# An overflow table in 14 operations, spread over the experts, and an earlier turning back of rows

**Profiler page.** How to read it: one execution, slowest core, us unless ns; L and a number is a source line. 1 busy time by engine, 2 the same in 40 slices (tenths; PEclk the granted TensorE clock), 3 DMA queues, 4 the chain that set the end, 5 groups by cost and what they waited for, 6 DMA issues and landing times.

```text
span 128.7 us, 1694 instructions
## 1 busy us (share of the span) xinstructions
PE 92.1 (72%) x495; PEld 70.8 (55%) x495; DVE 67.4 (52%) x237; ACT 50.0 (39%) x131; POOL 49.5 (38%) x68
## 2 busy tenths in 40 slices
PE   6999978487949472999899994577099999830000
PEld 2355865372646451699799993446089899420000
DVE  4770679687975404289176640338762742310062
ACT  4026678568931110242254861153024355330000
POOL 7377003403878786000000478526006252774000
PEclk9999999975699859599999999779856999995555
DMA  3979999940111121273000011101021101111474
GB/s 103 233 266 428 428 395 337 366 173 5 62 41 62 41 67 48 65 224 103 0 0 0 23 31 46 46 0 35 11 58 40 31 20 31 31 33 51 94 273 122
DMA packets 7593, 14.23 MB, mean 111 GB/s; under 512 B 1168, under 2 KB 5520, under 8 KB 6816
## 3 DMA queue, kind: packets, MB, share of 16 engines
q1 hardware_dynamic: 5440, 11.02, 25.1%
q0 software_dynamic: 1312, 2.31, 6.0%
q10 hardware_dynamic: 832, 0.79, 1.8%
HBM read 10.08 MB, written 4.03 MB: 110 GB/s over the span
## 4 chain that ended last, share of the span: by engine, by line
PE 30%; issue 24%; DVE 17%; another core or an unknown queue 11%; DMA 7%; ACT 4%; SPq 3%; POOL 1%; DVEq 0%; ACTq 0%; POOLq 0%
PE bank L992 5%; DMA ctxT_sb<-in_ctxT 4%; PE bank L971 4%; PE bank L969 4%; PE bank L970 3%; DMA w_sb<-parts 3%; DVE onehot L651 2%; PE bank L861 2%; PE bank L880 2%; PE bank L1002 1%; PE bank L821 1%; PE bank L828 1%; PE bank L854 1%; DVE x L809 1%
## 5 line engine op out<-in xcount | busy, mean ns | idle before, releaser
L969 PE MATMUL bank<-xgT,w_hi 128*128 128x288 f32 x64 | 25.1, 393 | 9.2 <-DVE kT L758 4.9
L477 ACT ACTIVATE xn<-bank 128x288 f32<-128x288 f32 x32 | 13.1, 408 | 33.8 <-PE bank L971 13.4
L359 POOL DMA_INDIRECT parts<-qT,xg x12 | 10.9, 909 | 35.4 <-ACT qT L491 32.6
L758 DVE TENSOR_TENSOR kT<-bank,xn 128x288 f32<-128x288 f32 x24 | 10.9, 456 | 24.1 <-issue 7.0
L969 PEld LDWEIGHTS bank<-xgT,w_hi 128*128 128x128 f32 x64 | 12.9, 201 | 13.6 <-DVE kT L758 5.6
L970 PE MATMUL bank<-xgT,w_lo 128*128 128x288 f32 x64 | 19.8, 310 | 0.0
L971 PE MATMUL bank<-xgT,w_hi 128*128 128x288 f32 x64 | 19.8, 309 | 0.0
L352 POOL DMA_INDIRECT expert_rows<-tok,slot x16 | 15.7, 983 | 9.6 <-DVE slot L637 5.0
L992 PE MATMUL bank<-kT,w_sb 128*128 128x288 f32 x48 | 18.0, 464 | 0.0
L359 POOL DMA_INDIRECT parts<-x_sb,xg x12 | 10.9, 907 | 8.4 <-ACT x_sb L491 5.7
L910 PE MATMUL bank<-ones 128*128 128x512 bf16 x34 | 13.1, 550 | 1.1 <-DVE ones L540 1.1
(11 more groups left out here) (152 smaller groups left out, 144.4 us busy)
## 6 DMA issues: line engine op xcount, KB each, us to landing
w_sb<-in_w1T SPq DMA_DIRECT2D x2, 1024.0 KB, 10.3
w_sb<-in_w3T SPq DMA_DIRECT2D x2, 1024.0 KB, 13.7
w_sb<-in_w2T SPq DMA_DIRECT2D x2, 1024.0 KB, 18.3
expert_rows<-xg SPq DMA_DIRECT2D x1, 1170.0 KB, 18.5
xg<-expert_rows SPq DMA_DIRECT2D x8, 146.2 KB, 3.0
x_sb<-in_x SPq DMA_DIRECT2D x2, 256.0 KB, 3.1
w_sb<-parts SPq DMA_DIRECT2D x2, 256.0 KB, 4.1
w_sb<-parts ACTq DMA_DIRECT2D x2, 256.0 KB, 4.5
```

Source lines behind the costliest of these rows:

```text
L359: nc.gpsimd.indirect_dma_start(parts[:, :], bass.IndirectOffsetOnAxis(ap=xg[:, e, k, D:D + 1].bitcast(U32), axis=0), y_sb[e % NY][0:L, k * ...
L477: nc.scalar.activation(sil[j % 2], ps_a[j % 2][:, 0:CAP], ACT.Silu).then_inc(s_sil, 1)
L758: dve_.tensor_tensor(hT[j % HC], ps_b[j % 2][:, 0:CAP], sil[j % 2], ALU.mult).then_inc(s_hid, 1)
L969: mm(ps[:, 0:CAP], w_hi[k][:, at], xT[:, 1, :], start=True, stop=False)
```

**Old kernel.**

| | before |
|---|---|
| time, median of 3 runs | 130.55 us (129.69 to 133.77) |
| profiled execution, its own time | 130.5 us |
| its span in the trace | 128.7 us |
| TensorE matmuls busy | 92.1 us (72%) |
| VectorE busy | 67.4 us (52%) |
| ScalarE busy | 50.0 us (39%) |
| GpSimd busy | 49.5 us (38%) |
| experts, first product to last | 38.1 to 111.4 us |

**Task.**

```python
x = x + attention(layernorm(x), ctx, ctx, Wq, bq, Wk, bk, Wv, bv)
xt = layernorm(x).reshape(-1, 128)
top_vals, top_idx = jax.lax.top_k(xt @ gate_w.T, 2)
top_w = jax.nn.softmax(top_vals, axis=-1)
combine = jnp.einsum('tke,tk->te', jax.nn.one_hot(top_idx, 8), top_w)
h = jax.nn.silu(jnp.einsum('td,ehd->eth', xt, w1)) * jnp.einsum('td,ehd->eth', xt, w3)
ye = jnp.einsum('eth,edh->etd', h, w2)
x = x + jnp.einsum('te,etd->td', combine, ye).reshape(x.shape)
```

**Change tried.** The overflow table is computed from differences of neighbouring flags in 14 operations, and its pieces are put behind the fourth chunks of the experts 1 to 4 and behind the third and fourth chunks of experts 5 and 6 (counted from 0); before, most of it stood in one piece behind expert 4. The copy of the counts moves to the third chunk of expert 0. Two constants for it are made by GpSimd at the start. On TensorE the last `down` of an expert comes in the first chunk of the next instead of the second, and `turn_out` in the second instead of the third; ScalarE's copies of the output move with them, `copy_yT` now ahead of the second chunk's SiLU.

```diff
--- before.py
+++ after.py
...
@@ -128,21 +130,18 @@
         ov_n = sb("ov_n", [P, E])
         ov_end = sb("ov_end", [P, E])
         ov_total = sb("ov_total", [P, 1], I32)
-        ov_passed = sb("ov_passed", [P, NOV, E])
-        ov_before = sb("ov_before", [P, NOV, E])
-        ov_expert = sb("ov_expert", [P, NOV])
-        ov_first = sb("ov_first", [P, NOV])
-        ov_k = sb("ov_k", [P, NOV])
+        ov_first = sb("ov_first", [P, E])
+
+        ov_passed = sb("ov_passed", [P, NOV, E + 1])
         ov_is = sb("ov_is", [P, NOV, E])
-        ov_isn = sb("ov_isn", [P, NOV, E])
-        ov_cnt = sb("ov_cnt", [P, NOV])
-        ov_left = sb("ov_left", [P, NOV])
-        ov_colf = sb("ov_colf", [P, NOV])
-        ov_valid = sb("ov_valid", [P, NOV, HC])
+
+        ov_of = sb("ov_of", [P, 3, E])
+        ov_prod = sb("ov_prod", [P, 3, NOV, E])
+        ov_sum = sb("ov_sum", [P, 3, NOV])
+        ov_lack = sb("ov_lack", [P, NOV])
         ov_spare = sb("ov_spare", [P, NOV, HC])
         ov_mask = sb("ov_mask", [P, NOV, HC], I32)
         ov_keep = sb("ov_keep", [P, NOV, HC])
-        ov_rowf = sb("ov_rowf", [P, NOV])
         ov_row = sb("ov_row", [P, NOV, HC], I32)
         ov_col = sb("ov_col", [P, NOV, HC], I32)
 
@@ -325,7 +324,7 @@
             rsqrt(0, 0)
             rsqrt(0, 1)
             for t, pattern, b, m in ((iota_e[:, :], [[1, E]], 0, 0), (iota_ov[:, :], [[1, NOV]], 0, 0),
-                                     (iota_step[:, :], [[P, OVT]], CAP, 0), (lane[:, :], [[0, 1]], 0, 1),
+                                     (iota_step[:, :], [[P, NOV]], CAP, 0), (lane[:, :], [[0, 1]], 0, 1),
                                      (spare_id[:, :], [[0, 1]], K2 * TOK + E * CAP, 1), (iota_hc[:, :], [[P, HC]], 0, 0),
                                      (col_row[:, :, :], [[1, KT], [KT, L]], 0, 0),
                                      (tok[:, 0, :, D].bitcast(I32), [[K2, B]], 0, K2 * B),
@@ -334,6 +333,8 @@
             pool.wait_ge(s_const, 12)
             nc.gpsimd.tensor_scalar(region[:, :], iota_e[:, :], REG / P, AHEAD / P, ALU.mult,
                                     ALU.add).then_inc(s_const, 1)
+            nc.gpsimd.tensor_scalar(minus_lane[:, :], lane[:, :], -1.0, None, ALU.mult).then_inc(s_const, 1)
+            nc.gpsimd.tensor_copy(spare[:, :], spare_id[:, :]).then_inc(s_const, 1)
             pool.wait_ge(s_bv, 16)
             for g in range(G):
                 pool.wait_ge(s_xn, (g + 1) * TG)
@@ -508,15 +509,15 @@
             copy_xgT(0)
             for e in range(E):
                 for c in range(HC):
-                    silu(HC * e + c)
                     if c == 1 and e:
                         copy_yT(e - 1)
+                    silu(HC * e + c)
+                    if c == 1 and 0 < e <= KP:
+                        raw_rows(e - 1)
+                    if c == 1 and e > KP:
+                        copy_rows(e - 1)
                     if c == 2 and e + 1 < E and e + 1 >= KP:
                         copy_xgT(e + 1)
-                    if c == 2 and 0 < e <= KP:
-                        raw_rows(e - 1)
-                    if c == 2 and e > KP:
-                        copy_rows(e - 1)
                     if c == 3 and e + 1 < KP:
                         copy_xgT(e + 1)
                     if e == KP and c > 0:
@@ -697,51 +698,56 @@
 
                 return t[:, :].unsqueeze(2).broadcast_to([P, NOV, HC])
 
+            def tokens_of_each():
+                link(dve_.tensor_copy(count[:, :], ps_rank[1][:, TG * E:(TG + 1) * E]))
+
+
+
             def overflow_count():
-
-                link(dve_.tensor_copy(count[:, :], ps_rank[1][:, TG * E:(TG + 1) * E]))
                 link(dve_.tensor_tensor(ov_over[:, :, :], count[:, :].unsqueeze(2).broadcast_to([P, E, OVT]),
-                                        iota_step[:, :].unsqueeze(1).broadcast_to([P, E, OVT]), ALU.is_gt))
+                                        iota_step[:, 0:OVT].unsqueeze(1).broadcast_to([P, E, OVT]), ALU.is_gt))
                 link(dve_.tensor_reduce(ov_n[:, :], ov_over[:, :, :], AX.X, ALU.add))
                 link(dve_.tensor_tensor_scan(ov_end[:, :], ov_n[:, :], zeros8[:, :], 0.0, ALU.add, ALU.add))
+
+            def overflow_experts():
                 dve_.tensor_scalar(ov_total[:, :], ov_end[:, E - 1:E], float(HC), None, ALU.mult).then_inc(s_ovtot, 1)
-
-            def overflow_table():
-
-
-                link(dve_.tensor_tensor(ov_passed[:, :, :], ov_end[:, :].unsqueeze(1).broadcast_to([P, NOV, E]),
+                link(dve_.tensor_tensor(ov_first[:, :], ov_end[:, :], ov_n[:, :], ALU.subtract))
+                dve_.scalar_tensor_tensor(out=ov_of[:, 0, :], in0=ov_first[:, :], scalar=float(P), in1=count[:, :],
+                                          op0=ALU.mult, op1=ALU.add)
+                dve_.scalar_tensor_tensor(out=ov_of[:, 1, :], in0=iota_e[:, :], scalar=float(REG), in1=count[:, :],
+                                          op0=ALU.mult, op1=ALU.add)
+                link(dve_.tensor_scalar(ov_of[:, 2, :], iota_e[:, :], float(H), None, ALU.mult))
+
+            def overflow_passed():
+                dve_.memset(ov_passed[:, :, 0:1], 1.0)
+                link(dve_.tensor_tensor(ov_passed[:, :, 1:], ov_end[:, :].unsqueeze(1).broadcast_to([P, NOV, E]),
                                         iota_ov[:, :].unsqueeze(2).broadcast_to([P, NOV, E]), ALU.is_le))
-                link(dve_.tensor_reduce(ov_expert[:, :], ov_passed[:, :, :], AX.X, ALU.add))
-                link(dve_.tensor_tensor(ov_before[:, :, :], ov_passed[:, :, :],
-                                        ov_n[:, :].unsqueeze(1).broadcast_to([P, NOV, E]), ALU.mult))
-                link(dve_.tensor_reduce(ov_first[:, :], ov_before[:, :, :], AX.X, ALU.add))
-                link(dve_.tensor_tensor(ov_k[:, :], iota_ov[:, :], ov_first[:, :], ALU.subtract))
-                link(dve_.tensor_tensor(ov_is[:, :, :], iota_e[:, :].unsqueeze(1).broadcast_to([P, NOV, E]),
-                                        ov_expert[:, :].unsqueeze(2).broadcast_to([P, NOV, E]), ALU.is_equal))
-                link(dve_.tensor_tensor(ov_isn[:, :, :], ov_is[:, :, :],
-                                        count[:, :].unsqueeze(1).broadcast_to([P, NOV, E]), ALU.mult))
-                link(dve_.tensor_reduce(ov_cnt[:, :], ov_isn[:, :, :], AX.X, ALU.add))
-                link(dve_.scalar_tensor_tensor(out=ov_left[:, :], in0=ov_k[:, :], scalar=float(-P), in1=ov_cnt[:, :],
-                                               op0=ALU.mult, op1=ALU.add))
-                link(dve_.tensor_scalar(ov_left[:, :], ov_left[:, :], float(-CAP), None, ALU.add))
-                every_lane = lane[:, :].unsqueeze(2).broadcast_to([P, NOV, HC])
-                link(dve_.tensor_tensor(ov_valid[:, :, :], each(ov_left), every_lane, ALU.is_gt))
-                link(dve_.tensor_scalar(ov_mask[:, :, :], ov_valid[:, :, :], -1.0, None, ALU.mult))
-                link(dve_.tensor_scalar(ov_keep[:, :, :], iota_hc[:, :].unsqueeze(1).broadcast_to([P, NOV, HC]), 0.0,
-                                        None, ALU.is_gt))
-                link(dve_.tensor_tensor(ov_spare[:, :, :], each(ov_left), every_lane, ALU.is_le))
-                link(dve_.tensor_tensor(ov_spare[:, :, :], ov_spare[:, :, :],
-                                        spare_id[:, :].unsqueeze(2).broadcast_to([P, NOV, HC]), ALU.mult))
-                link(dve_.tensor_scalar(ov_expert[:, :], ov_expert[:, :], float(E - 1), None, ALU.min))
-                link(dve_.tensor_scalar(ov_rowf[:, :], ov_expert[:, :], float(REG), float(CAP), ALU.mult, ALU.add))
-                link(dve_.tensor_scalar(ov_colf[:, :], ov_expert[:, :], float(H), None, ALU.mult))
-                link(dve_.tensor_scalar(ov_k[:, :], ov_k[:, :], float(OVT - 1), float(P), ALU.min, ALU.mult))
-                link(dve_.tensor_tensor(ov_col[:, :, :], each(ov_colf),
-                                        iota_hc[:, :].unsqueeze(1).broadcast_to([P, NOV, HC]), ALU.add))
-                link(dve_.tensor_tensor(ov_rowf[:, :], ov_k[:, :], ov_rowf[:, :], ALU.add))
-
-                link(dve_.scalar_tensor_tensor(out=ov_row[:, :, :], in0=each(ov_left), scalar=0.0, in1=each(ov_rowf),
-                                               op0=ALU.is_gt, op1=ALU.mult))
+                link(dve_.tensor_tensor(ov_is[:, :, :], ov_passed[:, :, 0:E], ov_passed[:, :, 1:], ALU.subtract))
+
+            def overflow_sums():
+                link(dve_.tensor_tensor(ov_prod[:, :, :, :], ov_is[:, :, :].unsqueeze(1).broadcast_to([P, 3, NOV, E]),
+                                        ov_of[:, :, :].unsqueeze(2).broadcast_to([P, 3, NOV, E]), ALU.mult))
+                link(dve_.tensor_reduce(ov_sum[:, :, :], ov_prod[:, :, :, :], AX.X, ALU.add))
+
+            def overflow_lack():
+
+                link(dve_.tensor_tensor(ov_lack[:, :], iota_step[:, :], ov_sum[:, 0, :], ALU.subtract))
+
+            def overflow_lanes():
+                dve.wait_ge(s_const, 15)
```

(48 more changed lines are left out.)

**Effect.** The edit cost 1.7% of the run time.

The changed kernel took 132.48 us (median of 10 runs, 130.94 to 134.06) against 130.66 us of the kernel before (10 runs, 128.65 to 133.77): a ratio of 1.0167, 95% interval 1.0097 to 1.0238. The change made it 1.8 us slower by the medians. Some executions of every kernel here take over 1.5% longer than its others; the medians take in all, the ratios only the faster ones.

The account below looks back on a forecast made before the run. TensorE's waits were taken to bound the kernel while the experts run. Terms 3.84 + 1.9 + 0.4 - 0.3 = 5.8 us less turned 130.55 into 124.7 us, range 122.2 to 128.2 us.

Parts of the forecast that it names:

- The table's block: Overflow table on VectorE from 87.12 to 92.76 us: cutting it up saves TensorE 3.84 us idle and 1.9 us slow clock.
- the two terms: At the overflow table: 3.84 us of TensorE's idle time and 1.9 us of slow clock after it, both to be saved.
- the 1.9 us of the forecast: Matmuls in the 5 us after the table's idle time: 18 take 4.73 us at clock 0.50 instead of 2.8 us.
- The pieces hidden by the double buffers: Table pieces of some 0.5 to 1.0 us in VectorE's chunks should be hidden by double buffers; 0.3 us charged in all.
- The earlier turning back: At the end: GpSimd scatters the second last expert sooner, so the last one starts perhaps 0.4 us sooner than 113.18 us.
- The stall of 3.51 us at 82.06 us: Stall without a releaser in the trace; may fall elsewhere once instruction streams shift, one more taking back 3.5 + 1.9 us.
- the rival with its 130.1 us: One more stall like that at 82.06 us, with its slow clock, cancels the gain; within 2% 0.13, slower 0.03.

Follow-up runs that it names:

- new table alone: The changed kernel with TensorE's and ScalarE's old order, the copy of the counts staying in expert 0's third chunk: 127.10 us against 129.91 us, ratio 0.9698.
- new order alone: The kernel before with last down and turning back one chunk sooner, old table behind expert 4, counts' copy in expert 0's third chunk: 134.15 us, ratio 1.0316.

**Why the prediction was wrong.**

**The outcome and its main cause.** I forecast 5.8 us less, 124.7 us; the kernel took 132.48 us against 130.66 us, 1.8 us more. TensorE's semaphore increments reach the other engines microseconds late while GpSimd issues strings of indirect scatters without a pause (1.22 us apart), and the new order makes ScalarE ask for such an increment a chunk sooner. The copy of expert 3's rows waits 5.69 us for the increment of a turning that had ended 5.38 us before it. Once done, it starts the next scatters before the held increments have drained: these come mostly 0.7 us or more apart instead of together, the one of expert 5's tokens 6.09 us late, and TensorE idles 5.02 us for the tokens. With the nine scatters of experts 0 to 2 left out, the old kernel took 124.07 us and the changed one 120.11 us: without that string the change gains 3.96 us. With only ScalarE's copies of the rows put back behind the next tokens, the changed kernel was 1.6% faster than the kernel before (129.18 against 131.70 us), and not 1.7% slower. Whether the wait itself or the early scatters behind it cost the time, no run separates; that the SiLU and the tokens' copy behind the rows start within 0.03 us of their own increments speaks for the scatters.

**How much of the miss that explains.** The stages of one profiled execution of each kernel, in us:

| | before | changed | new table alone | new order alone | changed, rows' copies put back |
|---|---|---|---|---|---|
| expert 2 begins | 63.23 | 66.61 | 65.46 | 66.52 | 65.81 |
| experts 2 and 3 | 10.84 | 11.00 | 10.82 | 11.00 | 10.94 |
| expert 4 | 12.13 | 13.82 | 12.20 | 16.60 | 11.78 |
| expert 5 | 12.02 | 7.70 | 6.19 | 8.78 | 8.40 |
| experts 6 and 7, to the last product | 13.15 | 12.75 | 13.36 | 12.50 | 12.87 |
| last product ends | 111.37 | 111.88 | 108.03 | 115.40 | 109.80 |

Laid on the new table, the new order costs 3.13 us in experts 4 and 5 (21.52 against 18.39 us); that is the part explained above. Another 3.38 us are lost before expert 2 begins, 2.23 us of them with the new table alone too. That part is as large, the forecast had nothing for it, and its cause is open (see below).

**The table's block, forecast as 3.84 us of idle time and 1.9 us of slow clock: the mechanism and the size were right, but the order took a part back.** With the new table alone expert 5 took 5.83 us less, where the two terms make 5.74. In the changed kernel it went from 12.02 to 7.70 us, 4.32 us less, and with the nine scatters left out from 11.83 to 5.74 us, 6.1 us less. The difference is about what the slow clock costs: in the changed kernel expert 5 starts behind another idle stretch of 5.0 us, and its first 14 matmuls take 4.27 us at the lower level (1.2 GHz) instead of the 2.1 us that the 0.149 us each of the later ones give. So the 1.9 us of the forecast were won with the table alone and not with the whole change: the clock was at the lower level from 88.9 to 95.7 us, after this idle stretch, as it had been from 92.2 to 99.0 us after the table's.

**The pieces hidden by the double buffers, charged with 0.3 us: held.** The two largest took 0.45 us each and TensorE waited for neither. The last load for the overflow loop was issued at 109.19 us, 2.7 us before the last product ended, and held nothing up: VectorE's first operation in the loop waited 0.80 us, as it had 0.77 us before.

**The earlier turning back as a gain of 0.4 us at the end: this step failed.** The term itself was 0.1 us: from the end of the last product to the last expert's first scatter 1.71 us instead of 1.81. Its price was not in the sum at all. I had priced the reordering by its last use alone and not by what stands beside each of the others. At expert 4 it stands beside the string of scatters, where ScalarE's wait for the turning is not 0.3 us, as beside expert 5 and later, but 5.7. The new order alone made the kernel 4.2 us slower (134.15 against 129.91 us); in its profile 3.29 of 4.03 us are lost before expert 2 begins and 1.23 us in experts 4 and 5, where the old table's block still stood in the same place.

**The stall of 3.51 us at 82.06 us, taken as something that might recur: the rival with its 130.1 us was the better forecast, with too small a chance.** I held it for a stall of unknown kind that falls somewhere, and gave no gain a chance of 0.16 in all. That rival came near in its time and not in its mechanism. The trace had the pieces: it lies inside the string of nine scatters, and at its end ScalarE and VectorE resume within 0.02 us of each other, at 81.60 and 81.61 us, though nothing they waited for had just ended by the timeline. That two engines wake together points to a third, and the record of increments has TensorE's at 81.54 and 81.58 us. That it doesn't merely move was shown by leaving the scatters out: expert 4 then takes 5.7 us in both kernels, instead of 12.13 and 13.82 us. In the changed kernel the same wait is deeper, and expert 4 takes 1.7 us more.

**What was not foreseen: expert 1.** It took 11.16 us instead of 8.34. Windows of the kernel before, then of the changed one (stretch, length, busy time and number of TensorE's matmuls first, and the granted clock as the third number from the end):

```profile
51.00:54.50 3.50, 3.44 (x12) 2.55 (x11) 1.17 (x4) 0.82 (x2) 0.00 (x0) 0.53 0.24 66
54.50:62.00 7.50, 7.11 (x49) 6.73 (x50) 6.13 (x20) 2.43 (x6) 0.00 (x0) 0.99 0.48 140
```

```profile
51.00:54.50 3.50, 1.28 (x4) 0.46 (x2) 0.00 (x0) 0.42 (x2) 0.47 (x1) 0.50 0.13 30
55.00:62.00 7.00, 6.55 (x26) 6.16 (x26) 3.75 (x12) 2.13 (x5) 0.00 (x0) 0.53 0.50 146
```

In both kernels the increments held during the first string, the 16 scatters of the tokens, come together only at 53.4 to 54.1 us. In the changed kernel an earlier one came sooner, the hidden product of expert 0's third chunk came at 47.73 us instead of 50.00, and TensorE was through with picking expert 1's tokens at 51.33 us instead of 53.48. Then it had one `down` to do and idled 3.16 us until 55.45 us, where it had idled 0.45 us; the clock was at the lower level until 61.6 us, where before it was at the full one from 54.6 us on. Expert 1 took 8.34 and 8.37 us in the kernel before with and without the nine scatters, behind idle times of 0.45 and 0.48 us, and 9.89 to 11.16 us in all six kernels that held a part of the change, behind 2.80 to 4.86 us. What they share is the copy of the counts in expert 0's third chunk; it comes behind that hidden product, and whether it has anything to do with the loss was not tried. Why one increment comes sooner is open too.

**How sure the parts are.** The order's cost (ratio 1.0316, 1.0247 to 1.0384) and the table's gain (0.9698, 0.9572 to 0.9824) have intervals that do not touch, nor does either touch 1. Multiplied they give 1.0004, where the whole change measured 1.0167 (1.0097 to 1.0238); with intervals of about 0.7 to 1.3% on the parts, that the two also hurt each other is possible and not shown by the times. That TensorE's own new order has a cost beside ScalarE's is likewise only hinted at, by 0.9837 (0.9732 to 0.9941) against 0.9698.

**What to carry to other kernels.**

Idle time without a releaser in the profile deserves an explanation before a reordering is priced: compare when the semaphore was incremented with when the instruction that sends it ended, and see which other engine's work frames the stretch. Where GpSimd issues a string of indirect scatters, don't let a wait for TensorE's result start the next scatters while increments are still held; break the string up, but within what GpSimd can still work off before the end. Count a clock term as won only if no other idle stretch stands before the same matmuls. And compare the stages one by one, those too that the change was not made for: 3.38 us of this loss lie before expert 2, and the total does not show them.

**What the runs showed of the hardware.**

- Strings of indirect scatters from GpSimd, 1.22 to 1.27 us from each other, go with TensorE's increments coming late, by up to 7.3 us in the string of nine and 11.7 us in that of 16 (the first `down` of the kernel before ended at 41.73 us, its increment came at 53.43 us); after the string the rest come some 0.05 us apart, if no scatter follows (seven in 0.29 us), and mostly 0.7 us or more apart where the next scatters had begun (88.97, 89.69, 90.45 us in the changed kernel). In the string of nine the lateness begins at its third or fourth scatter (kernel before: string from 72.31 us, a product's increment still in time at 75.26 us, the next one, due at 76.13 us, late), in the string of 16 some 6 us after its start by 0.6 us (a picking that ended at 36.49 us, its increment at 37.09 us) and by microseconds from 9 us on.
- The number of scatters is not what counts: the same nine at 2.9 to 3.5 us from each other delayed none of 42 increments by more than 0.02 us. Nor is 1.22 us between them enough by itself: behind these nine followed sixteen more at 1.22 us, with little left for TensorE to do, and what was due at 106.93 and 108.86 us came within 0.04 us, by the operations that start on it, and only the increment due at 110.47 us came 1.34 us late. Increments of ScalarE and VectorE inside the same string were not late: in the kernel before, a hidden product ended at 76.52 us and a SiLU at 79.15 us, and their increments came at 76.53 and 79.16 us. By which path the increments are held no run here shows.
- The scatters themselves are not late: first increments of their landings stand 2.0 us behind the issue at the string's start and at its end alike (72.31 to 74.31 us, 79.60 to 81.57 us). The whole landing takes longer: in the kernel that waits for each before the next, the next one started at best 2.9 us after the issue.
